# First attention: the turned k and q leave PSUM by ScalarE, and each PSUM unit counts its own finished jobs

### What is the reference?

```python
mu = jnp.mean(x, axis=-1, keepdims=True)
var = jnp.mean(jnp.square(x - mu), axis=-1, keepdims=True)
xn = (x - mu) * jax.lax.rsqrt(var + EPS) * ln_g + ln_b
q = (xn @ Wq + bq).reshape(B, T, H, D // H)
k = (xn @ Wk + bk).reshape(B, T, H, D // H)
v = (xn @ Wv + bv).reshape(B, T, H, D // H)
scale = 1.0 / math.sqrt(D // H)
attn = jnp.einsum('bnhd,bmhd->bnmh', q, k) * scale
w = jax.nn.softmax(attn, axis=2)
y = jnp.einsum('bnmh,bmhd->bnhd', w, v).reshape(B, T, D)
...
x = x + _L0_attn_a_ref(_layernorm(x, axis=-1), ...)
x = x + _L0_ffn_ref(_layernorm(x, axis=-1), ...)
x = x + _L0_attn_b_ref(_layernorm(x, axis=-1), ...)
x = x + _L0_ffn_ref(_layernorm(x, axis=-1), ...)
```

### What does the change do?

In the first attention (not in the second, which has the mask) ScalarE copies the turned k and q out of the PSUM unit; shifted q, maxima and sums stay with VectorE. ScalarE does so between exponentials: a job of an odd place 2s-1 is copied after the exponential of head 0 of slot s, one of an even place 2s after that of head 2 of slot s, and one of the last place after the step's last exponential. Since two engines now empty units, one semaphore for finished jobs no longer tells which job is done; each of the two units gets a semaphore of its own, and all waits are reckoned by it, in both attentions. The first maximum of a pair waits for the k copy and for the q copy.

```diff
@@ -491,7 +491,8 @@
-            unit_filled, unit_done = sem(c, "unit_filled"), sem(c, "unit_done")
+            unit_filled = sem(c, "unit_filled")
+            unit_done = [sem(c, f"unit_done{u}") for u in range(2)]
...
+            def job_done(eng, steps, rest):
+
+                eng.wait_ge(unit_done[rest % 2], JOBS // 2 * steps + rest // 2 + 1)
+
+            def on_act(job):
+                return not causal and job[0] in ("k", "q")
...
-            def unit_job(pe, job, number, static_number, i_prep, par_prep, i):
-                ubuf = unit[static_number % 2]
-                if not (type(number) is int and number < 2):
-                    pe.wait_ge(unit_done, number - 1)
+            def unit_job(pe, job, steps, rest, i_prep, par_prep, i, turned):
+
+                ubuf = unit[rest % 2]
+                if type(steps) is not int or rest >= 2:
+                    job_done(pe, steps, rest - 2)
...
                     if job == FIRST_MAX(pair):
-                        pe.wait_ge(unit_done, number - (since_prologue if prologue else since)[pair])
+                        for behind in turned[pair]:
+                            job_done(pe, steps, rest - behind)
...
+            def turn(act, job, steps, rest, par_prep):
+
+                kind, pair = job
+                act.wait_ge(unit_filled, JOBS * steps + rest + 1)
+                dst = kt[par_prep] if kind == "k" else qt_max
+                nc.scalar.activation(dst[:, pair, :], unit[rest % 2][:].bitcast(BF16)[:, 0:SEQ],
+                                     ACT.Copy).then_inc(unit_done[rest % 2], 1)
+
             def act_step(act, i, par, first=False, prep=True, ahead=True, last=False):
+                jobs = list(walk(i, par, first, prep, ahead, last))
+
+                def turns_at(place):
+                    for at, job, steps, rest, quad, parity in jobs:
+                        if at == place and on_act(job):
+                            turn(act, job, steps, rest, parity)
+
                 for slot in range(NS):
...
                         nc.scalar.activation(probs[:, u % NP, off:BANK], score[u % 3][:, off:BANK], ACT.Exp,
                                              scale=scale).then_inc(probs_ready, 1)
+                        if g == 0 and slot:
+                            turns_at(2 * slot - 1)
+                        elif g == 2:
+                            turns_at(2 * slot)
+                turns_at(2 * NS - 1)
                 if last:
                     copy_sums(act, i, 1, alone=True)

             @block.scalar
             def _(act):
+                for job, n, quad in prologue_jobs():
+                    if on_act(job):
+                        turn(act, job, 0, n, quad)
                 drive(act, act_step)
...
             def dve_step(dve, i, par, first=False, prep=True, ahead=True, last=False):
-                for s, job, number, static, quad, parity in walk(i, par, first, prep, ahead, last):
-                    dve_job(dve, job, number, static, parity, quad)
+                for _, job, steps, rest, quad, parity in walk(i, par, first, prep, ahead, last):
+                    if not on_act(job):
+                        dve_job(dve, job, steps, rest, parity, quad)
```

More of the change, by code:

```diff
@@ L566, in jobs_before, with first_of @@
                 return JOBS * i + JOBS - 1
-            def job_parity(i):
-                return 0 if type(i) is int and i == 0 else 1
+            def first_of(i):
+                return (0, jobs_before(i)) if type(i) is int else (i, JOBS - 1)
             assert JOBS % 2 == 0
+            def job_done(eng, steps, rest):
+                eng.wait_ge(unit_done[rest % 2], JOBS // 2 * steps + rest // 2 + 1)
+            def on_act(job):
+                return not causal and job[0] in ("k", "q")
             def same_bank_before(u):
@@ L582, in attention, with shifted_done @@
             assert len(flat) == JOBS and len(PROLOGUE) == NPREP and flat[0] == FIRST_MAX(0)
-            def shifted_done(i, pair):
+            def shifted_done(eng, i, pair):
                 if type(i) is int and i == 0:
-                    return PROLOGUE.index(("shifted", pair)) + 1
+                    job_done(eng, 0, PROLOGUE.index(("shifted", pair)))
+                    return
                 after = JOBS - (S1_AT if pair else S0_AT) - 1
-                return jobs_before(i) - (after - 2 + pair if type(i) is int and i == QUADS - 1 else after)
+                steps, rest = first_of(i)
+                job_done(eng, steps, rest - 1 - (after - 2 + pair if type(i) is int and i == QUADS - 1 else after))
             assert S1_AT == JOBS - 2 and flat[S1_AT - 1] == ("k", 0)
@@ L594, in quad_summed @@
                 if i < QUADS - 1:
-                    eng.wait_ge(unit_done, jobs_before(i + 1) + (Y1_AT if i < QUADS - 2 else 0) + 1)
+                    job_done(eng, 0, jobs_before(i + 1) + (Y1_AT if i < QUADS - 2 else 0))
                 else:
-                    eng.wait_ge(unit_done, JOBS * QUADS)
+                    job_done(eng, 0, JOBS * QUADS - 1)
             def build(pool, i, links):
@@ L692, in weigh @@
                                      stop=slot in (HALF0 - 1, NS - 1)).then_inc(probs_used, 1)
-            def unit_job(pe, job, number, static_number, i_prep, par_prep, i):
-                ubuf = unit[static_number % 2]
-                if not (type(number) is int and number < 2):
-                    pe.wait_ge(unit_done, number - 1)
+            def unit_job(pe, job, steps, rest, i_prep, par_prep, i, turned):
+                ubuf = unit[rest % 2]
+                if type(steps) is not int or rest >= 2:
+                    job_done(pe, steps, rest - 2)
                 kind = job[0]
-                prologue = type(number) is int and number < NPREP
+                prologue = type(steps) is int and rest < NPREP
                 if kind in ("k", "q", "shifted"):
@@ L734, in unit_job, with in_step @@
                 ins.then_inc(unit_filled, 1)
-            since_prologue = [PROLOGUE.index(FIRST_MAX(p)) - PROLOGUE.index(("q", p)) - 1 for p in range(2)]
-            since = [0, flat.index(FIRST_MAX(1)) - flat.index(("q", 1)) - 1]
+            behind = lambda jobs, pair: [jobs.index(FIRST_MAX(pair)) - jobs.index((kind, pair)) for kind in "kq"]
+            in_prologue = [behind(PROLOGUE, pair) for pair in range(2)]
+            assert flat[JOBS - 3:] == [("k", 0), ("shifted", 1), ("q", 0)]
+            def in_step(first, jobs):
+                names = [job for _, job, *_ in jobs]
+                return [[2, 1] if first else [3, 1], behind(names, 1) if FIRST_MAX(1) in names else None]
             def walk(i, par, first, prep, ahead, last):
-                n = 0
+                steps, rest = first_of(i)
                 for place, jobs in enumerate(step_jobs(first, prep, ahead, last)):
@@ L749, in walk @@
                             quad = i - 1 if job[1] == 1 and place < 2 * NS else i
-                        yield place, job, jobs_before(i) + n, job_parity(i) + n, quad, parity
-                        n += 1
+                        yield place, job, steps, rest, quad, parity
+                        rest += 1
             def pe_step(pe, i, par, first=False, prep=True, ahead=True, last=False):
@@ L756, in jobs_at @@
                 def jobs_at(place):
-                    for at, job, number, static, quad, parity in jobs:
+                    for at, job, steps, rest, quad, parity in jobs:
                         if at == place:
-                            unit_job(pe, job, number, static, quad, parity, quad)
-                pe.wait_ge(unit_done, shifted_done(i, 0))
+                            unit_job(pe, job, steps, rest, quad, parity, quad, turned)
+                turned = in_step(first, jobs)
+                shifted_done(pe, i, 0)
                 for slot in range(NS):
@@ L765, in pe_step @@
                     if slot == 0:
-                        pe.wait_ge(unit_done, shifted_done(i, 1))
+                        shifted_done(pe, i, 1)
                     scores_of(pe, i, par, slot, first, (2,))
@@ L800, in _ @@
                 for job, n, quad in prologue_jobs():
-                    unit_job(pe, job, n, n, quad, quad, quad)
+                    unit_job(pe, job, 0, n, quad, quad, quad, in_prologue)
                 drive(pe, pe_step)
@@ L814, in copy_sums @@
                 nc.scalar.activation(ysum[:], weighted[:], ACT.Copy).then_inc(sum_copied, 1)
-            def act_step(act, i, par, first=False, prep=True, ahead=True, last=False):
+            def turn(act, job, steps, rest, par_prep):
[4 more added lines that the diff above has]
+                                     ACT.Copy).then_inc(unit_done[rest % 2], 1)
+            def act_step(act, i, par, first=False, prep=True, ahead=True, last=False):
+                jobs = list(walk(i, par, first, prep, ahead, last))
+                def turns_at(place):
+                    for at, job, steps, rest, quad, parity in jobs:
```

(32 more changed lines are left out.)

### Where does the old version spend its time?

One profiled execution on the slowest core, in us unless ns is written; L12 is line 12 of the kernel. 1 busy time (PEld: TensorE's weight loads), 2 busy tenths in 40 slices (PEclk: granted clock), 3 DMA queues, 4 the chain that ended last, 5 costly groups with the idle time before them and its releaser, 6 DMA issues. The chain is left out here.

```text
span 1168.1 us, 32542 instructions
## 1 busy us (share of the span) xinstructions
PE 1001.9 (86%) x13648; PEld 509.5 (44%) x13656; DVE 747.8 (64%) x1428; ACT 611.8 (52%) x1093; POOL 232.1 (20%) x382
## 2 busy tenths in 40 slices
PE   6889999999999988869988878898889989668898
PEld 3412223222222221569887423343334323358787
DVE  5598898988989860433446677667866762332354
ACT  2105777777777788429421016556655557146641
POOL 5502164271620000100103520221122000100010
PEclk9758999999999999989998769789988879899999
DMA  8100000000000000000000830000000000000001
GB/s 182 37 0 1 1 10 11 1 10 0 10 1 1 1 1 1 3 4 4 2 3 11 170 39 2 10 6 5 11 10 6 6 10 10 10 4 4 3 3 39
DMA packets 77770, 18.80 MB, mean 16 GB/s; under 512 B 67712, under 2 KB 76928, under 8 KB 77248
## 3 DMA queue, kind: packets, MB, share of 16 engines
q1 hardware_dynamic: 76320, 16.39, 7.6%
q10 hardware_dynamic: 1312, 0.43, 0.2%
HBM read 9.48 MB, written 5.24 MB: 13 GB/s over the span
## 5 line engine op out<-in xcount | busy, mean ns | idle before, releaser
L828 ACT ACTIVATE probs<-score 128x512 f32<-128x512 f32 (+3 forms) x896 | 445.0, 555 | 318.6 <-PE score L663 188.8
L726 PE MATMUL unit<-kt,qt_max 56*128 56x512 bf16 (+3 forms) x896 | 277.7, 404 | 62.6 <-DVE mx L854 26.8
L854 DVE TENSOR_REDUCE mx<-unit 128x1 f32<-128x1024 f32 x256 | 299.5, 1218 | 17.9 <-PE unit L726 16.5
L663 PE MATMUL score<-qt,kt 56*128 56x512 bf16 (+3 forms) x896 | 282.1, 378 | 12.9 <-ACT probs L828 11.6
L690 PE MATMUL weighted<-probs,v_aug 128*32 128x512 f32 (+3 forms) x1792 | 236.5, 599 | 0.6
L850 DVE CUSTOM_DVE_ANT_0 masked<-unit,late 128x128 bf16<-128x128 f32 (+7 forms) x256 | 184.6, 755 | 63.6 <-PE unit L726 60.8
L663 PEld LDWEIGHTS score<-qt,kt 56*128 56x128 bf16 x896 | 76.1, 95 | 241.1 <-ACT probs L828 200.7
L726 PEld LDWEIGHTS unit<-kt,qt_max 56*128 56x128 bf16 x896 | 56.2, 97 | 182.5 <-DVE mx L854 89.5
L620 POOL COPY v_aug<-qkv 128x256 f32<-128x256 f32 x14 | 5.6, 400 | 372.3 <-PE weighted L690 372.3
L1246 ACT ACTIVATE hid<-pair 64x1024 f32<-64x1024 f32 (+1 forms) x24 | 20.6, 877 | 82.0 <-PE pair L1128 53.8
L690 PEld LDWEIGHTS weighted<-probs,v_aug 128*32 128x32 f32 x1792 | 36.3, 110 | 55.4 <-issue 34.7
(11 more groups left out here) (181 smaller groups left out, 1343.3 us busy)
## 6 DMA issues: line engine op xcount, KB each, us to landing
scratch_qkv<-rows SPq DMA_DIRECT2D x8, 384.0 KB, 3.5
qkv<-scratch_qkv SPq DMA_DIRECT2D x32, 96.0 KB, 3.1
x<-in_L_attn_a_x SPq DMA_DIRECT2D x4, 256.0 KB, 4.9
wd<-in_L_ffn_W_down SPq DMA_DIRECT2D x1, 1024.0 KB, 8.1
router_dn<-router_dn SPq DMA_DIRECT2D x1, 1024.0 KB, 6.8
scratch_y<-y SPq DMA_DIRECT2D x8, 128.0 KB, 4.5
yrows<-scratch_y SPq DMA_DIRECT2D x8, 128.0 KB, 2.1
out<-x SPq DMA_DIRECT2D x8, 128.0 KB, 1.9
```

The source lines that it names most:

```text
L663: ins = nc.tensor.matmul(score[u % 3][:, off:BANK], kt[par][rows, g // 2, kb * P:kb * P + P], qt[par][rows, g // 2, qh * BANK + off:(qh + ...
L726: ins = nc.tensor.matmul(ubuf[:, h:end], qt_max[rows, pair, t * P:t * P + P], kt[par_prep][rows, pair, h:end], start=True, stop=True)
L828: nc.scalar.activation(probs[:, u % NP, off:BANK], score[u % 3][:, off:BANK], ACT.Exp, scale=scale).then_inc(probs_ready, 1)
L854: nc.vector.reduce_max(mx[:, pair, t, g:g + 1], ubuf[:, 0:width], AXX).then_inc(unit_done, 1)
```

### What were the times without the change?

| | before |
|---|---|
| median of 3 runs | 1154.73 us |
| lowest, highest | 1154.12, 1169.85 us |
| the profiled execution, its own time | 1170.03 us |
| span of the profile | 1168.1 us |
| busy TensorE (matmul) | 1001.9 us, 86% |
| busy VectorE | 747.8 us, 64% |
| busy ScalarE | 611.8 us, 52% |
| busy GpSimd | 232.1 us, 20% |
| mean granted clock of TensorE | 0.911 |

### What did the forecast say?

It took TensorE (44.31 us) and VectorE (43.14) as tightly balanced in a 48 us step. Seven steps at 2.2 us plus six borders at 0.9 gave 21, less 1 of prologue, part absorbed: 11 us, so 1166 us, between 1148 and 1182.

### Faster or slower?

Change in run time: +3.3%.

| | before | after |
|---|---|---|
| median | 1159.82 us (4 runs) | 1199.33 us (4 runs) |
| lowest, highest | 1154.12, 1169.85 us | 1192.62, 1205.25 us |
| ratio | | 1.0329, 95% interval 1.0229 to 1.0430 |
| the profiled execution, its own time | 1170.03 us | 1192.62 us |
| span of the profile | 1168.1 us | 1190.8 us |

The kernel became slower by 3.3%. VectorE gave up 20 us of work and ScalarE took on 31 us.

What follows compares the result with a forecast made beforehand.

Steps and rivals of the forecast that it cites:

- nothing comes back on VectorE: First attention's steps: of at most 22 us of copies taken off VectorE, almost nothing returns, as it mostly idled before them.
- the prologue: Start of the first attention, before its steady steps: about 1 us was to come back.
- how late the refill comes: Mid-step k copy: TensorE refills the PSUM unit 1.6 us later and VectorE idles about 1.2 us.
- The step's border: Between steps: k copy delays q's transposes about 0.5 us, q's copy adds 0.4 us; 0.9 us at each of six.
- the second q copy: Second q copy of a step: looks like the k copy, about 1.0 us.
- part absorbed by the slack: First attention: TensorE's slack in VectorE's long stretches absorbs part of the added delay, leaving 11 us.
- the unreduced sum: First attention, before absorption: seven steps at 2.2 us and six borders at 0.9 us, 21 us, less 1 us of prologue.
- its slower case: First attention: nothing absorbed, delayed exponentials also hold up scores, 28 copies at 1.0 us, 1182 us; slower by over 2%: 0.20.

### Why was the prediction wrong?

The prediction named the main mechanism, a late refill of the buffer, and mis-sized the sum: 11 us forecast, 39.5 us measured between the medians (1159.82 to 1199.33). In the profiles the first attention alone is 32.5 us longer. The step that failed most is the subtraction at its end: it added up about 20 us of delay and took 11, for a slack of TensorE that absorbed nothing. Another 5 us of the distance between the forecast of 1166 us and the 1199.33 is the starting point: the forecast set out from 1154.73 us, the median of three executions of before, and four have 1159.82.

**Main cause.** ScalarE empties the PSUM unit too late. Such a unit is one of the two buffers that TensorE fills in turn. ScalarE copies the turned k or q only behind an exponential whose score TensorE makes after the transposes, while TensorE, working in order, wants to refill that unit. TensorE stood still 1.60 us at each mid-step copy, and VectorE, relieved of 0.69 us a copy, idled 1.20 us and then 0.31 us instead, where it had reduced without a gap. With all copies still on ScalarE but ahead of that exponential, the stall fell to 0.36 us and the first attention from 462.2 to 438.3 us (before: 429.7); the kernel's ratio fell from 1.0329 to 1.0165 and its median from 1199.33 to 1179.70 us. So about 24 of the 32.5 us (20 us between the medians) hang on the place of the copy in ScalarE's order, not on its length or load. No run divides the other 8.6 us; that ScalarE's added load makes most of them is likely, as shown below, and a gap of 0.31 us behind each mid-step copy was left too.

**Right: nothing comes back on VectorE.** The prediction said that VectorE mostly had idle time just before its copies, so that taking 0.69 us off it frees nothing. Before, it idled 0.37, 1.49 and 0.64 us in front of three of its four copies; after, its busy time fell by 20 us, and the prologue, each of the six steps and what follows them all became longer.

**Right: how late the refill comes.** Forecast were a refill 1.6 us later than before and 1.2 us of idle VectorE at the k copy. In the trace the refill came 2.36 us behind the end of the transposes instead of 0.79, 1.6 us later, with a stall of 1.60 us, and VectorE idled 1.20 us. The copy was forecast at 1.02 us from another ScalarE copy out of PSUM and took 1.019. The step's border, where a new quad's maxima begin, was forecast at 0.9 us and came to 0.7. The prediction sized the second q copy at about 1.0 us; its stall and its gaps are those of the k copy.

**Wrong: "part absorbed by the slack".** The prediction added up 21 us and then took 11, because TensorE has slack in VectorE's long stretches of maxima. Nothing was absorbed. Where VectorE reduced without a gap, it was itself the limit, so the 1.5 us that it now idles there are lost whatever slack TensorE has. A step at full clock took 51.6 us instead of 47.9: 3.7 us against 3.1 in the unreduced sum. Copying only the second pair on ScalarE made steps from 50.9 us on, that is 3.1 us for the two mid-step copies, where the sum had 2.2: each has a second gap, of 0.31 us, that the prediction didn't see. The unreduced 20 us, 0.6 us more in each of seven steps, 2.5 us more in the prologue and the 3 to 5 us of the clock below come to about 30 to 32 us, an estimate that meets the 32.5 measured.

**Wrong: the prologue.** 1 us was to come back; 1.5 us were added. TensorE runs there near half clock (0.52 granted between 42 and 94 us of the trace after, 0.54 before), and the time between runs of maxima didn't shorten when VectorE no longer copied: 8.19 us from the first maximum to the seventh, before and after. The first copies, 1.02 instead of 0.69 us, stand in front of the first maximum, which came 0.4 us later, and the copies that end the prologue added 0.7 us more.

**Missing: TensorE's clock.** Behind some stalls the granted clock fell to 0.50, that is 1.2 GHz, for some 2.5 to 3.5 us; in the two cases looked at TensorE had been busy 2.40 of the 4 us before, and behind the first of them eight matmuls of values took 1.93 us instead of 1.06. Two steps with such a fall took 52.8 and 52.9 us instead of 51.6. Cut into stretches of 51 to 56 us, the stage after shows four with a mean of 0.97 and one of 0.94; before, cut at the same places, two showed 0.97. With some 1.2 us for a fall, about 3 to 5 us of the 32.5 are of this kind, an estimate. That the stalls set the falls off is likely and not shown. The Trainium skill, page "TensorE: Matmul & The Clock Gate", in the part "Wait — 56ns, not 53.3ns?", puts matmuls of 512 columns 426.7 ns apart at 1.2 GHz and 215.7 ns at 2.4 GHz. The eight matmuls of this trace took 1.82 times as long (1.93 against 1.06 us), which agrees with such a halving.

**Missing: the price of the new counting.** The prediction gave no price to counting finished jobs by one semaphore (a counter that engines wait on) for each PSUM unit. With the counting alone in both attentions and no copy moved the kernel took 1.0107 (1.0056 to 1.0157) of before, and with it in the second attention alone 1.0067 (1.0024 to 1.0110). At the same granted clock, though, it costs only some 2 us (0 to 3 in the pairs compared): at 0.917 before took 1168.09 and 1168.74 us and the counting alone 1171.20, while the whole change in the first attention alone added 28 us at the same clock (1191.04 and 1194.81 against 1164.74 and 1165.59 us, at 0.918). The rest of the counting's price goes with a lower clock, 0.914 on average against 0.927. Why the clock was lower stays open; the pattern of the first attention's steps was the same with it. What the 39.5 us have beyond the first attention's 32.5 can be this, or scatter: the interval of the ratio alone spans 27 to 50 us.

**The load of ScalarE.** As much work on ScalarE that nobody waits for, with VectorE copying as before, made the first attention 8.4 us longer than before. That is 6.0 us longer than in the profile with the counting alone, one of whose steps ran at a clock of 0.93 and was 3.2 us longer for it. So the load costs some 6 to 8 us, in part by falls of the clock. The prediction named delayed exponentials only in its slower case, 1182 us, still 17 us short of the 1199.33.

The Trainium skill, page "VectorE: DVE Perf Modes", in "Specifications", says that ScalarE sits closer to PSUM and VectorE closer to SBUF. Here the copy of 128x1024 bf16 out of PSUM took 1.02 us on ScalarE and 0.69 us on VectorE, so as a reason to move this copy the measurement speaks against it.

### What carries over to other kernels?

Before work is handed to an engine with more idle time, ask what else stands ahead of it in that engine's order, and whether what stands ahead depends on work that the filling engine does later: 1.28 us of the delay here came before the copy even began, and copying ahead of that exponential alone gave back 24 us of the stage. Idle time just before an operation suggests that removing it there frees nothing, as it was here for three copies of four. In a loop of two buffers with an in-order filler, add up the delays of the refill in full where the reader of the buffers is the limit; slack of the other engine absorbed none of them here.

### What did the runs show of the hardware?

- A stall of 1.60 us in a stretch without a longer one was sometimes followed by half clock and sometimes not: at 206 to 210 us and at 259 to 263 us of the changed kernel TensorE was busy 2.40 of 4 us alike, and only the second was followed by a stretch at 0.50. The price, about 1.2 us a fall (an estimate from two steps), came on top of the stall.
- Counting finished jobs with one semaphore for each of two PSUM units instead of one for both, all jobs in the same order on the same engine, came with 0.7% in the second attention alone and 1.1% in both, where I had expected nothing. At the same granted clock it was some 2 us.
- The time of one kernel goes with its mean granted clock: the kernel before took, for example, 1148.63 us at 0.939 and 1168.17 us at 0.915. Executions compared at the same clock told the waits from the clock where the medians mixed them.
- A copy of 128x1024 bf16 out of PSUM took 1.02 us on ScalarE and 0.69 us on VectorE.
- Single executions of one and the same stage scatter: the second attention with the old counting took 364.4 and 370.4 us, at granted clocks of 0.84 and 0.83. Effects of 1% need many timed runs, and one profile doesn't place them.
